# Another order of the second stage's steps in an eight-core kernel of two attention layers and two expert layers

**Profile.** The page is one execution under the profiler, slowest core; times in us unless marked ns, Lnnn a source line. Parts: engine busy times, 40 slices in busy tenths (PEclk is TensorE's granted clock), DMA queues, the critical chain, the costliest instruction groups (busy, mean ns, idle before and its releaser), DMA issues.

```text
span 789.3 us, 17490 instructions; the slowest of 8 cores (779.0 to 789.3 us)
## 1 busy us (share of the span) xinstructions
PE 616.0 (78%) x7606; PEld 378.2 (48%) x7617; DVE 456.6 (58%) x918; ACT 201.7 (26%) x349; POOL 202.0 (26%) x163
## 2 busy tenths in 40 slices
PE   5999787989899997947996675453855787668997
PEld 2485444655565655534654543341424444344664
DVE  4436879677888777354697234338670444363333
ACT  1222542335332333401332110010210111213332
POOL 1021977226222000431233023100110112112222
PEclk8656988768999998978999678556885989869999
DMA  8400040000210212023212001100331010003220
GB/s 242 154 0 1 1 120 1 2 0 0 70 28 15 58 50 80 3 56 89 71 57 54 4 3 17 42 2 0 82 81 29 29 37 21 2 6 103 67 68 27
DMA packets 35551, 35.03 MB, mean 44 GB/s; under 512 B 19601, under 2 KB 25554, under 8 KB 34962
## 3 DMA queue, kind: packets, MB, share of 16 engines
q1 hardware_dynamic: 35474, 33.91, 15.5%
HBM read 30.62 MB, written 3.28 MB: 43 GB/s over the span
## 4 chain that ended last, share of the span: by engine, by line
PE 34%; DVE 14%; issue 5%; DMA 3%; ACT 2%; POOL 2%; SPq 0%; DVEq 0%; POOLq 0%
PE bank L367 13%; PE bank L404 7%; PE bank L1533 3%; DVE fb_h L583 2%; PE bank L1556 2%; PE bank L360 1%; DMA xt_d<-t_scratch 1%; PE bank L1604 1%; PE bank L1592 1%; DVE fb_th L574 1%; PE bank L1578 1%; DMA fb_spread<-fb_weights 1%; PE bank L1571 1%; DVE k_raw L1803 1%; POOL fb_hp L487 1%
## 5 line engine op out<-in xcount | busy, mean ns | idle before, releaser
L487 POOL TENSOR_TENSOR fb_hp<-fb_h,fb_hp 128x512 f16<-128x512 f32 x54 | 67.8, 1255 | 240.6 <-ACT fb_hp L476 240.6
L404 PE MATMUL bank<-WD,fb_hp 128*128 128x256 f16 x648 | 88.2, 288 | 13.0 <-POOL fb_hp L487 12.8
L404 PEld LDWEIGHTS bank<-WD,fb_hp 128*128 128x128 f16 x648 | 64.4, 103 | 35.7 <-POOL fb_hp L487 17.7
L574 DVE TENSOR_TENSOR fb_th<-fb_th,fb_spread 128x512 f32<-128x512 f32 x48 | 33.6, 700 | 66.3 <-ACT fb_th L468 50.1
L476 ACT CAST fb_hp<-fb_h 128x512 f16<-128x512 f32 x54 | 33.3, 618 | 114.3 <-DVE fb_h L583 114.0
L367 PE MATMUL bank<-fb_xt,WU 128*128 128x512 f16 x216 | 58.2, 403 | 2.8 <-DVE fb_h L583 2.8
L468 ACT ACTIVATE fb_th<-bank,FS 128x512 f32<-128x512 f32 x54 | 37.1, 687 | 78.5 <-PE bank L367 78.4
L367 PE MATMUL bank<-fb_xt,WG 128*128 128x512 f16 x216 | 56.8, 396 | 0.0
L285 POOL TENSOR_TENSOR ve<-ve,consts 128x1 f32<-128x1 f32 (+1 forms) x20 | 16.0, 801 | 139.3 <-DVE ve L280 139.3
L583 DVE SCALAR_TENSOR_TENSOR fb_h<-bank,FU,fb_th 128x512 f32<-128x512 f32 x54 | 40.4, 749 | 17.5 <-PE bank L367 15.6
L367 PEld LDWEIGHTS bank<-fb_xt,WU 128*128 128x128 f16 x216 | 20.6, 102 | 29.1 <-DVE fb_h L583 5.2
(11 more groups left out here) (311 smaller groups left out, 1199.2 us busy)
## 6 DMA issues: line engine op xcount, KB each, us to landing
fb_spread<-fb_weights SPq DMA_DIRECT2D x48, 256.0 KB, 3.3
up<-fa_weights SPq DMA_DIRECT2D x12, 256.0 KB, 3.2
gate_down<-in_gate SPq DMA_DIRECT2D x1, 2304.0 KB, 14.8
up<-in_up SPq DMA_DIRECT2D x1, 2304.0 KB, 20.3
gate_down<-in_down SPq DMA_DIRECT2D x1, 2304.0 KB, 11.3
X<-in_x SPq DMA_DIRECT2D x2, 512.0 KB, 12.7
WR<-in_w_rkvo SPq DMA_DIRECT2D x1, 1024.0 KB, 7.0
gate_down<-fa_weights SPq DMA_DIRECT2D x4, 256.0 KB, 3.2
```

What stands on the lines that cost most here:

```text
L404: last = pe.matmul((YA, YB)[t // 2][:, (t % 2) * C:(t % 2) * C + C], self.hp[:, e % 2, ph, t * P:t * P + P], WD[:, pw, e, :], start=e == 0 ...
L487: eng.tensor_tensor(self.hp[:, e % 2, 1, :], self.h[:, :], self.hp[:, e % 2, 0, :], ALU.subtract)\
L574: dve.tensor_tensor(th, th, self.spread[r % SLOTS], ALU.mult).then_inc(self.s["wd"], 1)
```

**Old kernel.**

- time, median of 2 runs: 797.14 us (791.0 and 803.29)
- time of the profiled execution: 791.07 us
- its span (slowest core; all cores): 789.3 us (779.0 to 789.3)
- TensorE busy: 616.0 us, 78%
- VectorE busy: 456.6 us, 58%
- ScalarE, GpSimd busy: 201.7 us, 202.0 us
- stage 2: from about 307 us to the end
- mean granted TensorE clock: 0.840 to 0.845 of full speed (medians of the dies)

**Reference program.**

```
x = x + attn_a(layernorm(x), ...)   # stage 1
x = x + ffn(layernorm(x), ...)      # 16 routed experts (top 4) and 2 shared
x = x + attn_b(layernorm(x), ...)   # delta rule: S += b*k*(v - k.S); o = q.S; then a norm
x = x + ffn(layernorm(x), ...)
```

**Patch.** Only the text with the order of stage 2 is changed. Parts of it, before (-) and after (+); "..." marks what is left out:

```diff
 SCHEDULE_2 = """
-    norm_x2.0 ffn_turn.0 route.0*3 rank_groups.0 project_in.0 project.0.0 +1 keys_turn.0.0 +1 keys_turn.0.1 +1
-    rates.0 +1 project.0.2 keys_sum.0.0 +1 keys_sum.0.1 +1 project.0.1 +1 keys_scale.0.0 +1 pairs.0.0
-    keys_scale.0.1 +1 pairs.0.1 +1 values_turn.0.0 +1 values_turn.0.1 +1 rank_experts.0 weigh.0 parts.0
-    invert.0.1.0 +1 invert.0.1.1 +2 invert.0.2.0 +2 invert.0.2.1 +2 invert.0.3.0 +2 invert.0.3.1 +2
...
-    cross.0.7.0 +2 cross.0.7.1 +1 +6 ffn_out.0 norm_x2.1 apply.0.0 apply.0.1 key_state.0.0 project_in.1
-    update.0.0 outputs.0.0 key_state.0.1 project.1.0 update.0.1 outputs.0.1 key_state.0.2 keys_turn.1.0
...
-    update.0.8 outputs.0.8 key_state.0.9 values_turn.1.0 update.0.9 outputs.0.9 key_state.0.10 values_turn.1.1
...
-    finish.0.3.1 finish.0.3.2 finish.0.3.3 finish.0.3.4 invert.1.1.0 invert.1.1.1 invert.1.2.0 invert.1.2.1
-    invert.1.3.0 invert.1.3.1 ffn_turn.1 route.1 rank_groups.1 +4 invert.1.4.0 invert.1.4.1 invert.1.5.0
...
-    +2 cross.1.6.1 +2 cross.1.7.0 +2 cross.1.7.1 +2 apply.1.0 apply.1.1 +1 key_state.1.0 +1 update.1.0 +1
...
-    finish.1.3.4 ffn_turn.2 route.2 rank_groups.2 rank_experts.2 ffn_out.1 +5 weigh.2 parts.2 +101 ffn_out.2
+    norm_x2.0 ffn_turn.0 route.0 +1 rank_groups.0 +2 project_in.0 +2 project.0.0 rank_experts.0 +1 project.0.2
+    +4 keys_turn.0.0 +1 weigh.0 +1 keys_turn.0.1 keys_sum.0.0 keys_sum.0.1 rates.0 keys_scale.0.0 parts.0
+    keys_scale.0.1 +1 pairs.0.0 +4 pairs.0.1 +5 invert.0.1.0 +6 invert.0.1.1 invert.0.2.0 invert.0.2.1 +1
...
+    cross.0.0.0 cross.0.0.1 cross.0.1.0 cross.0.1.1 +6 cross.0.2.0 cross.0.2.1 project.0.1 +3 values_turn.0.0
+    cross.0.3.0 +2 cross.0.3.1 +1 cross.0.4.0 +3 cross.0.4.1 cross.0.5.0 cross.0.5.1 +6 cross.0.6.0 cross.0.6.1
+    +6 cross.0.7.0 +1 cross.0.7.1 +15 apply.0.0 +2 values_turn.0.1 +1 ffn_out.0 norm_x2.1 apply.0.1
...
+    key_state.0.9 outputs.0.8 update.0.9 key_state.0.10 outputs.0.9 update.0.10 invert.1.1.0 invert.1.1.1
+    invert.1.2.0 key_state.0.11 invert.1.2.1 invert.1.3.0 invert.1.3.1 outputs.0.10 update.0.11 invert.1.4.0
+    invert.1.4.1 invert.1.5.0 key_state.0.12 invert.1.5.1 invert.1.6.0 invert.1.6.1 outputs.0.11 update.0.12
...
+    turn_out.0.3 finish.0.3.0 invert.1.15.0 finish.0.3.1 finish.0.3.2 invert.1.15.1 finish.0.3.3 cross.1.0.0
+    project.1.1 finish.0.3.4 cross.1.0.1 cross.1.1.0 cross.1.1.1 cross.1.2.0 ffn_turn.1 route.1 cross.1.2.1 +2
+    cross.1.3.0 +1 cross.1.3.1 rank_groups.1 cross.1.4.0 +1 rank_experts.1 weigh.1 cross.1.4.1 +2 cross.1.5.0 +1
+    cross.1.5.1 cross.1.6.0 +3 parts.1 +1 cross.1.6.1 cross.1.7.0 +1 cross.1.7.1 +5 values_turn.1.0 +11
+    values_turn.1.1 apply.1.0 +4 apply.1.1 +2 key_state.1.0 update.1.0 +1 outputs.1.0 key_state.1.1 +1
...
+    turn_out.1.3 finish.1.1.4 +1 finish.1.2.3 +1 finish.1.3.0 +2 finish.1.3.1 finish.1.3.2 +3 finish.1.3.3
+    finish.1.2.4 finish.1.3.4 +5 ffn_turn.2 +3 route.2 +1 rank_groups.2 +8 rank_experts.2 +3 weigh.2 +6 parts.2
+    +4 ffn_out.1 +108 ffn_out.2
 """
```

More of the change, by code:

```diff
@@ L54 @@
 SCHEDULE_2 = """
-    norm_x2.0 ffn_turn.0 route.0*3 rank_groups.0 project_in.0 project.0.0 +1 keys_turn.0.0 +1 keys_turn.0.1 +1
-    rates.0 +1 project.0.2 keys_sum.0.0 +1 keys_sum.0.1 +1 project.0.1 +1 keys_scale.0.0 +1 pairs.0.0
-    keys_scale.0.1 +1 pairs.0.1 +1 values_turn.0.0 +1 values_turn.0.1 +1 rank_experts.0 weigh.0 parts.0
-    invert.0.1.0 +1 invert.0.1.1 +2 invert.0.2.0 +2 invert.0.2.1 +2 invert.0.3.0 +2 invert.0.3.1 +2
-    invert.0.4.0 +2 invert.0.4.1 +2 invert.0.5.0 +2 invert.0.5.1 +2 invert.0.6.0 +2 invert.0.6.1 +2
@@ L60 @@
[L60 to L64, removed]
@@ L65 @@
-    cross.0.7.0 +2 cross.0.7.1 +1 +6 ffn_out.0 norm_x2.1 apply.0.0 apply.0.1 key_state.0.0 project_in.1
-    update.0.0 outputs.0.0 key_state.0.1 project.1.0 update.0.1 outputs.0.1 key_state.0.2 keys_turn.1.0
-    update.0.2 outputs.0.2 key_state.0.3 keys_turn.1.1 update.0.3 outputs.0.3 turn_out.0.0 rates.1
-    finish.0.0.0 finish.0.0.1 finish.0.0.2 project.1.2 finish.0.0.3 finish.0.0.4 key_state.0.4 keys_sum.1.0
-    update.0.4 outputs.0.4 key_state.0.5 keys_sum.1.1 update.0.5 outputs.0.5 key_state.0.6 project.1.1
@@ L70 @@
-    update.0.6 outputs.0.6 key_state.0.7 keys_scale.1.0 update.0.7 outputs.0.7 turn_out.0.1 pairs.1.0
-    finish.0.1.0 finish.0.1.1 finish.0.1.2 keys_scale.1.1 finish.0.1.3 finish.0.1.4 key_state.0.8 pairs.1.1
-    update.0.8 outputs.0.8 key_state.0.9 values_turn.1.0 update.0.9 outputs.0.9 key_state.0.10 values_turn.1.1
-    update.0.10 outputs.0.10 key_state.0.11 update.0.11 outputs.0.11 turn_out.0.2 finish.0.2.0 finish.0.2.1
-    finish.0.2.2 finish.0.2.3 finish.0.2.4 key_state.0.12 update.0.12 outputs.0.12 key_state.0.13 update.0.13
@@ L75 @@
-    outputs.0.13 key_state.0.14 update.0.14 outputs.0.14 key_state.0.15 outputs.0.15 turn_out.0.3 finish.0.3.0
-    finish.0.3.1 finish.0.3.2 finish.0.3.3 finish.0.3.4 invert.1.1.0 invert.1.1.1 invert.1.2.0 invert.1.2.1
-    invert.1.3.0 invert.1.3.1 ffn_turn.1 route.1 rank_groups.1 +4 invert.1.4.0 invert.1.4.1 invert.1.5.0
-    invert.1.5.1 invert.1.6.0 invert.1.6.1 invert.1.7.0 invert.1.7.1 invert.1.8.0 invert.1.8.1 invert.1.9.0
-    invert.1.9.1 invert.1.10.0 invert.1.10.1 rank_experts.1 +4 invert.1.11.0 invert.1.11.1 invert.1.12.0
@@ L80 @@
-    invert.1.12.1 invert.1.13.0 invert.1.13.1 weigh.1 parts.1 invert.1.14.0 +1 invert.1.14.1 +2 invert.1.15.0
-    +2 invert.1.15.1 +2 cross.1.0.0 +2 cross.1.0.1 +1 cross.1.1.0 +2 cross.1.1.1 +2 cross.1.2.0 +2 cross.1.2.1
-    +2 cross.1.3.0 +1 cross.1.3.1 +2 cross.1.4.0 +2 cross.1.4.1 +2 cross.1.5.0 +2 cross.1.5.1 +1 cross.1.6.0
-    +2 cross.1.6.1 +2 cross.1.7.0 +2 cross.1.7.1 +2 apply.1.0 apply.1.1 +1 key_state.1.0 +1 update.1.0 +1
-    outputs.1.0 key_state.1.1 +1 update.1.1 +1 outputs.1.1 +1 key_state.1.2 update.1.2 +1 outputs.1.2 +1
@@ new lines @@
+    +4 keys_turn.0.0 +1 weigh.0 +1 keys_turn.0.1 keys_sum.0.0 keys_sum.0.1 rates.0 keys_scale.0.0 parts.0
+    keys_scale.0.1 +1 pairs.0.0 +4 pairs.0.1 +5 invert.0.1.0 +6 invert.0.1.1 invert.0.2.0 invert.0.2.1 +1
+    invert.0.3.0 +1 invert.0.3.1 invert.0.4.0 +3 invert.0.4.1 invert.0.5.0 invert.0.5.1 invert.0.6.0
+    invert.0.6.1 invert.0.7.0 +5 invert.0.7.1 invert.0.8.0 invert.0.8.1 invert.0.9.0 +3 invert.0.9.1 +3
+    invert.0.10.0 +1 invert.0.10.1 +3 invert.0.11.0 +3 invert.0.11.1 invert.0.12.0 +1 invert.0.12.1 +1
@@ new lines @@
+    invert.0.13.0 +1 invert.0.13.1 +2 invert.0.14.0 invert.0.14.1 +4 invert.0.15.0 +1 invert.0.15.1 +1
+    cross.0.0.0 cross.0.0.1 cross.0.1.0 cross.0.1.1 +6 cross.0.2.0 cross.0.2.1 project.0.1 +3 values_turn.0.0
+    cross.0.3.0 +2 cross.0.3.1 +1 cross.0.4.0 +3 cross.0.4.1 cross.0.5.0 cross.0.5.1 +6 cross.0.6.0 cross.0.6.1
+    +6 cross.0.7.0 +1 cross.0.7.1 +15 apply.0.0 +2 values_turn.0.1 +1 ffn_out.0 norm_x2.1 apply.0.1
+    key_state.0.0 project_in.1 update.0.0 key_state.0.1 outputs.0.0 update.0.1 project.1.0 key_state.0.2
@@ new lines @@
+    outputs.0.1 update.0.2 outputs.0.2 key_state.0.3 update.0.3 outputs.0.3 key_state.0.4 update.0.4
+    keys_turn.1.0 turn_out.0.0 outputs.0.4 keys_turn.1.1 key_state.0.5 outputs.0.5 keys_sum.1.0 keys_sum.1.1
+    update.0.5 finish.0.0.0 project.1.2 rates.1 key_state.0.6 update.0.6 outputs.0.6 finish.0.0.1 key_state.0.7
+    finish.0.0.2 keys_scale.1.0 outputs.0.7 turn_out.0.1 finish.0.1.0 update.0.7 finish.0.1.1 finish.0.1.2
+    finish.0.0.3 finish.0.1.3 keys_scale.1.1 finish.0.0.4 pairs.1.0 pairs.1.1 key_state.0.8 update.0.8
@@ new lines @@
+    key_state.0.9 outputs.0.8 update.0.9 key_state.0.10 outputs.0.9 update.0.10 invert.1.1.0 invert.1.1.1
+    invert.1.2.0 key_state.0.11 invert.1.2.1 invert.1.3.0 invert.1.3.1 outputs.0.10 update.0.11 invert.1.4.0
+    invert.1.4.1 invert.1.5.0 key_state.0.12 invert.1.5.1 invert.1.6.0 invert.1.6.1 outputs.0.11 update.0.12
+    invert.1.7.0 turn_out.0.2 invert.1.7.1 invert.1.8.0 invert.1.8.1 key_state.0.13 invert.1.9.0 outputs.0.12
+    finish.0.2.0 invert.1.9.1 update.0.13 invert.1.10.0 invert.1.10.1 key_state.0.14 invert.1.11.0 finish.0.2.1
@@ new lines @@
+    outputs.0.14 invert.1.11.1 outputs.0.13 update.0.14 finish.0.2.2 invert.1.12.0 invert.1.12.1 key_state.0.15
+    outputs.0.15 invert.1.13.0 finish.0.2.3 invert.1.13.1 finish.0.1.4 invert.1.14.0 finish.0.2.4 invert.1.14.1
+    turn_out.0.3 finish.0.3.0 invert.1.15.0 finish.0.3.1 finish.0.3.2 invert.1.15.1 finish.0.3.3 cross.1.0.0
+    project.1.1 finish.0.3.4 cross.1.0.1 cross.1.1.0 cross.1.1.1 cross.1.2.0 ffn_turn.1 route.1 cross.1.2.1 +2
+    cross.1.3.0 +1 cross.1.3.1 rank_groups.1 cross.1.4.0 +1 rank_experts.1 weigh.1 cross.1.4.1 +2 cross.1.5.0 +1
@@ new lines @@
+    cross.1.5.1 cross.1.6.0 +3 parts.1 +1 cross.1.6.1 cross.1.7.0 +1 cross.1.7.1 +5 values_turn.1.0 +11
+    values_turn.1.1 apply.1.0 +4 apply.1.1 +2 key_state.1.0 update.1.0 +1 outputs.1.0 key_state.1.1 +1
+    update.1.1 outputs.1.1 key_state.1.2 +1 update.1.2 +1 key_state.1.3 +1 outputs.1.2 update.1.3 +1 outputs.1.3
```

(7 more changed lines are left out.)

**After the run.** Change in run time: -9.8%.

The changed kernel took 716.18 us (median of 11 runs) where the kernel before took 806.09 us (median of 10). The ratio is 0.9018, 95% interval 0.8974 to 0.9062: 9.8% faster, about 78 us at the 795 us that I take for the kernel before from here on. The medians lie 90 us apart because more runs of the kernel before were disturbed; the ratio leaves such runs out. The forecast was 749 us, range 730 to 772: the direction was right, and the gain was larger than the range allowed.

A forecast was written before the change was run, and what follows sets the result against it. TensorE was taken to bound the second stage only where expert steps are at hand. Gaps filled, 15 + 20 + 9 + 2 = 46 us off 791, gave 745; with some lost to VectorE's queue, 749 us, range 730 to 772.

The forecast's parts named there:

- Row 0's preparation: From 307 to 445 us: routing 0 ahead of the pair products, about 15 expert steps behind the cross products; gains 15 us.
- The row-1 inversion into chain 0 and routing beside the cross products: From 520 to 586 us: inversion fills VectorE's idle time in chain 0, routing overlaps; 66 us become about 42, net 20 us.
- The overlap of the routing: Routing of the next expert run runs beside the row-1 cross products, so the 5.5 us wait for the weights' transfer goes.
- 22 expert steps ahead of chain 1: About 22 expert steps fill the 23 us ahead of chain 1, TensorE idle 15.5, and leave chain 1; gains 9 us.
- The last routing filled: Last expert steps of run 1 fill the last routing, 32 us with 13.7 idle; half is gained, 7 us.
- 108 steps left against 101: Expert steps that then remain, at the tail's rate of 3.9 us for six; costs 5 us.
- The risk named: Row-1 inversion between chain-0 updates: a late problems' transfer stalls VectorE and chain 0 by 15 us or more; about 785 us.

**Why the prediction missed the size.**

The main cause of the measured gain is that work whose turn was not yet urgent no longer stands in VectorE's in-order queue ahead of the step that the critical path waits for. Two pieces of it were shown, 37 of about 78 us. The larger, which the forecast did not have at all, is the normalisation of finished output blocks (`finish`). Before, its five parts stood together behind every fourth chunk of a chain and held the chain's next add (`vn`): 9.3 us from one to the next, the last 3.6 of them with its product ready. With row 1's first three groups alone put back in blocks, the changed kernel went from a ratio of 0.9018 to the kernel before to 0.9357: 27 us. The other is the expert steps among the products that invert row 1, 10 us. The Trainium skill, page "PSUM — Partial Sum Buffer", section "Engine vs sequencer instructions", calls the queues of ScalarE, VectorE and GpSimd strict FIFO; the traces agree, with an add that began only behind the last part of the block.

Step by step:

- **Row 0's preparation, forecast 15 us.** The traces show 15.0 less 1.7 us, and putting that part back cost 19 us (11 to 28). Right in size: TensorE's idle there fell from 29 to 17 us. The forecast moved 15 expert steps behind the cross products; it was 10 (18 against 8), and what the routing's new place gave was not measured apart.
- **The row-1 inversion into chain 0 and routing beside the cross products, forecast 20 us: 66 us would become 42, and chain 0 would grow by 4.** The traces show 41: chain 0 went from 79.0 to 70.0 us, and the stretch behind it from 61.3 to 29.0. This term fell short by 21 us, in us the most. The inversion's move is worth 10 us (with it put back behind the chain, ratio 0.9143), near its 12.4 us of VectorE time. The overlap of the routing, which the forecast put its trust in, could not be measured (0.9043 with the routing in one block). What the sum lacked is that only 12 expert steps lie ahead of the last product of the row-1 inversion, where 42 did: with 21 of them put back among the cross products the stretch grew from 33.1 to 44.5 us, and the kernel by 10 us. The other 9 and the inversion's own work make up the way from 44.5 to the 61.3 us of the kernel before; that part was not measured apart. I priced the stretch by TensorE's idle time and did not see the experts as what held VectorE.
- **22 expert steps ahead of chain 1, forecast 9 us, because chain 1 "has fewer to carry".** This is the step whose mechanism failed. The traces show 24 us (27.1 less 2.7). Chain 1 did get 12 steps fewer, but the chain was held by the blocks as well, and for these the sum had no term. Four kernels separate the two:

| chain 1, us (TensorE busy) | finish in blocks | finish spread |
|---|---|---|
| 49 expert steps | 68.9 (56.2) | 52.7 (50.5) |
| 37 expert steps | 64.2 (46.4) | 41.8 (41.7) |

  Fewer steps alone saved 4.7 us, spreading alone 16.2, both 27.1, 6 more than the sum. The whole kernels say the same: spreading gave 14 us (7 to 21, both rows) in the order before and 27 (plus or minus 5, row 1 alone) in the changed one. With the steps fewer and the blocks left, TensorE was idle 18 us in the chain; with the blocks gone and the steps left, it was busy 50.5 of 52.7 us and bounded the chain itself. (The kernels also differ in where the last group stands, in the rhythm of the steps and in whether the output products come ahead of the next chunk's first product, so the corners are good to a few us.)
- **The last routing filled, 7 us gained, and 108 steps left against 101, 5 us lost: forecast 2 us.** The tail grew by 3.5 us. The filling worked: TensorE's idle time in the tail fell from 20.7 to 11.5 us. The other term was too small. The whole tail holds 145 expert steps where it held 121 (30 left the stretch up to the store of the row-1 inverses and 12 left chain 1; 18 of them went to the gap ahead of chain 1 and 24 to the tail), and TensorE was busy 102.3 us in it against 89.6: 24 more steps for 3.5 us more time. The finish parts that now end behind chain 1 cost little: with row 1's first three groups back in blocks the tail took 112.6 us in place of 113.8.
- **The risk named, that the row-1 problems' transfer lands late and stalls chain 0,** did not come: the row-1 inversion began with no idle time before it.

The effects undone one by one add up to 27 + 19 + 10 + 2 + 10 = 68 of the 78 us, which by the intervals of the ratios is good to about 14 us; the 2 is not clear of zero. The rest was not tried by itself. Candidates lie in chain 0, which took 72.0 us from its first `vn` to the last copy to `outT`, and 60.5 after the change with the row-1 inversion inside. Putting that inversion back behind it brought it only to 58.7, and spreading both rows' groups in the kernel before took 4.2 us off. That leaves row 0's groups in the new order, the row-1 value projection and the values' transposes that moved out of the chain, and the output products that now come behind the next chunk's first product.

Chain 0 is still held in the same way. In the kernel after, two of its gaps between one `vn` and the next are 11.2 and 17.4 us long (451.34 to 462.52 and 464.34 to 481.77), with no idle time before the second `vn` of either. In the first VectorE stood 8.28 us at a step of row 1's preparation that waited for ScalarE. What taking them out would give was not tried.

**What to carry to other kernels.**

- Where several streams share in-order engines, don't price a reorder by idle time alone. Follow the critical stream on each engine that it uses, and for each of its steps ask what stands directly ahead of it in that queue. A long gap between two steps of a recurrence, with no idle time before the second, is a blocked queue, which the rows of waits do not show as a wait.
- Split an epilogue with round trips through other engines at each round trip, and let the recurrence pass between the parts. Expert steps belong behind the last step that a transfer waits for, where they cover the transfer, and not among the steps that lead to it (with 22 put back there the kernel took 10 us more).
- Such repairs need not add up: when each uncovers the other's bound, both together can give more than the sum, as in chain 1 here. Count where the moved steps end up; here it was the tail, which had idle time for most of them.

**What the hardware showed.**

A blocked chain costs twice. In the kernel with row 1's blocks put back, windows ahead of the second block, in it, and behind it:

```profile
579.00:588.90 9.90, 9.40 (x256) 5.14 (x250) 2.92 (x9) 1.41 (x4) 0.00 (x0) 0.75 0.09 30
588.90:595.25 6.35, 1.28 (x22) 0.43 (x20) 4.58 (x12) 1.23 (x3) 2.20 (x3) 0.92 0.01 3
595.25:602.00 6.75, 6.75 (x145) 3.58 (x146) 2.16 (x6) 0.62 (x1) 1.16 (x1) 0.57 0.16 39
```

TensorE was busy 1.28 of 6.35 us in the block, and in the next 6.75 us the granted clock was 0.57, near the lower of its two levels (1.2 of 2.4 GHz). Three expert matmuls of 512 columns took 1.39 us there and 0.75 us at full clock. The window ahead of the block has a low clock too, 0.75, and it begins just behind the block before this one. Over chain 1 the clock was 0.84 with the blocks and 0.95 without, and the same steps kept TensorE busy 46.4 and 41.7 us.

A VectorE operation took three times as long beside a GpSimd one. Timeline of the same kernel:

```profile
593.76 1.15 POOL L487 TENSOR_TENSOR fb_hp<-fb_h,fb_hp 128x512 f16<-128x512 f32 x1
593.83 1.23 DVE L292 TENSOR_SCALAR N<-X,mv,ve 128x256 f32<-128x256 f32 x1 [0.65 <-POOL ve L285]
```

The same operation took 0.41 us with GpSimd idle (at 648.14 in the kernel before). The Trainium skill, page "SBUF — State Buffer", section "SBUF: two separate sides", has GpSimd and those VectorE operations that run in a two-port mode or read two inputs from SBUF share a pair of ports as an exclusive lock, held for a whole instruction by the one that starts first. The spans here fit it: the VectorE one, with one tensor of SBUF as input, began 0.07 us after the GpSimd one and ended 0.15 us after it. Whether it ran in a two-port mode no trace here shows; alone it takes as long as an addition of two tensors of the same size (0.42 us). The same pair of spans stands at the end of each of the three blocks.
